# Moving a stage's decays, low part and maskings behind the first group's routing

**Profile.** One profiled execution on the slowest core, in us unless ns is written; L12 is line 12 of the kernel. 1 busy time (PEld: TensorE's weight loads), 2 busy tenths in 40 slices (PEclk: granted clock), 3 DMA queues, 4 the chain that ended last, 5 costly groups with the idle time before them and its releaser, 6 DMA issues.

```text
span 183.6 us, 4213 instructions
## 1 busy us (share of the span) xinstructions
PE 160.8 (88%) x1657; PEld 86.2 (47%) x1668; DVE 125.7 (68%) x334; ACT 81.4 (44%) x119; POOL 74.2 (40%) x106
## 2 busy tenths in 40 slices
PE   7956799599999999999999999999999998978820
PEld 2512544236634456346347546899775631211200
DVE  4889799979668999696447543634666578958610
ACT  0486971744242662423452124000075459986900
POOL 3468882886020051200072007002877057875440
PEclk9999999999999999999999999999999999999975
DMA  2998999000346003360299999995999957989570
GB/s 93 253 335 310 397 366 219 3 14 0 114 130 220 4 0 110 134 220 4 42 254 361 355 379 354 351 384 176 274 323 342 400 171 230 353 309 370 228 327 0
DMA packets 32179, 40.90 MB, mean 223 GB/s; under 512 B 6592, under 2 KB 24160, under 8 KB 32160
## 3 DMA queue, kind: packets, MB, share of 16 engines
q1 hardware_dynamic: 27464, 27.55, 46.2%
q0 software_dynamic: 3968, 12.98, 19.8%
q10 hardware_dynamic: 728, 0.10, 0.3%
HBM read 27.96 MB, written 12.66 MB: 221 GB/s over the span
## 4 chain that ended last, share of the span: by engine, by line
PE 52%; DMA 15%; DVE 9%; ACT 6%; issue 5%; POOL 5%; SPq 4%; ACTq 1%; DVEq 0%
PE duo L1234 19%; PE duo L1392 8%; DMA y_rows<-wb 7%; PE duo L1243 6%; DMA u_lo<-in_lora_b_t 5%; ACT hid L630 3%; DMA turns<-y_rows,yrow_sb 3%; PE duo L1209 3%; PE duo L1185 3%; PE duo L1413 2%; PE duo L1194 2%; PE duo L1173 2%; POOL ph L582 2%; POOL tables L593 2%; ACT hid L730 2%
## 5 line engine op out<-in xcount | busy, mean ns | idle before, releaser
L730 ACT ACTIVATE hid<-duo 128x1024 f32<-128x1024 f32 x31 | 30.1, 1021 | 28.7 <-PE duo L1413 27.7
L1234 PE MATMUL duo<-c_hi,wb 128*128 128x512 f16 x128 | 41.5, 379 | 0.6
L561 POOL TENSOR_TENSOR u_lo<-u,u_hi 128x512 bf16<-128x512 f32 x15 | 17.3, 1171 | 55.5 <-ACT u_hi L656 55.5
L630 ACT ACTIVATE hid<-duo,bias_h 128x512 f32<-128x512 f32 x32 | 19.8, 690 | 17.7 <-PE duo L1173 17.7
L1234 PEld LDWEIGHTS duo<-c_hi,wb 128*128 128x128 f16 (+1 forms) x128 | 12.5, 98 | 16.5 <-issue 3.4
L1234 PE MATMUL duo<-c_lo,wb 128*128 128x512 bf16 x53 | 20.1, 379 | 0.0
L966 DVE SCALAR_TENSOR_TENSOR u<-duo,bb_col,u 128x512 f32<-128x512 f32 x16 | 11.4, 746 | 9.2 <-PE duo L1243 9.2
L1413 PE MATMUL duo<-tmask,c_t 32*128 32x512 f16 (+1 forms) x192 | 13.2, 377 | 4.2 <-DVE tmask L1120 2.3
L656 ACT CAST u_hi<-u 128x512 f16<-128x512 f32 x16 | 9.7, 624 | 14.5 <-DVE u L966 14.4
L1424 PE MATMUL duo<-hid,down_sb 128*32 128x512 f32 x120 | 16.0, 605 | 0.0
L493 POOL DMA_INDIRECT w_raw<-in_w_sess,row_w x12 | 12.9, 1072 | 7.2 <-DVE row_w L776 4.1
(11 more groups left out here) (213 smaller groups left out, 304.7 us busy)
## 6 DMA issues: line engine op xcount, KB each, us to landing
x_sb<-in_x SPq DMA_DIRECT2D x16, 256.0 KB, 7.4
u<-in_x_steps SPq DMA_DIRECT2D x4, 1024.0 KB, 7.7
x_rows<-u SPq DMA_DIRECT2D x8, 512.0 KB, 5.6
x_sb<-k_rev SPq DMA_DIRECT2D x16, 256.0 KB, 5.6
toep<-k_rev SPq DMA_DIRECT2D x8, 256.0 KB, 5.1
y_rows<-c_hi SPq DMA_DIRECT2D x4, 512.0 KB, 5.8
toep<-in_w_base_t SPq DMA_DIRECT2D x1, 1024.0 KB, 8.0
ph<-k_rev SPq DMA_DIRECT2D x4, 256.0 KB, 6.4
```

What stands on the lines that cost most here:

```text
L561: nc.gpsimd.tensor_tensor(u_lo[:, i, :, b], u[:, g % 2, i], u_hi[:, i, :, b], ALU.subtract).then_inc(s_ul, 1)
L630: nc.scalar.activation(hid0[:, (4 * m + r) % 8, :], cond_banks(m)[r][:, :], ACT.Gelu, bias=bias_h[:, 4 * m + r:4 * m + r + 1]).then_inc(s_ ...
L730: nc.scalar.activation(hid1[:, 2 * v % 8:2 * v % 8 + 2, :], ps_u(v)[:, :, :], ACT.Gelu).then_inc(s_ug, 1)
L1234: mm(acc[:, :], w[:, k, P * i:P * (i + 1)], c[:, g % 2, k, :], start=(k == 0 and w is wb_hi and c is c0_hi), stop=False, skip_group_check= ...
```

**Starting point.**

| | before |
|---|---|
| median of 3 runs | 186.96 us (184.22 to 188.09) |
| profiled execution, its own time | 185.51 us |
| span of its profile | 183.6 us |
| PE busy | 160.8 us (88%) |
| DVE busy | 125.7 us (68%) |
| ACT busy | 81.4 us (44%) |
| POOL busy | 74.2 us (40%) |

**Computes.**

```python
def _get_kernel(log_dt, C, log_A_real, A_imag, length):
    Cc = C[..., 0] + 1j * C[..., 1]
    dt = jnp.exp(log_dt)
    A = -jnp.exp(log_A_real) + 1j * A_imag
    dtA = A * dt[:, None]
    P = dtA[:, :, None] * jnp.arange(length, dtype=jnp.float32)
    Cs = Cc * (jnp.exp(dtA) - 1.0) / A
    return 2.0 * jnp.einsum('hn,hnl->hl', Cs, jnp.exp(P)).real

base = xf @ W_base.T + b_base                      # first block's linear layer
rw, sel = jax.lax.top_k(xf @ W_router.T, TOP_K)    # routing, softmax of the two
w = jnp.einsum('tk,tke->te', jax.nn.softmax(rw, axis=-1), jax.nn.one_hot(sel, NUM_EXPERTS))
lora = jnp.einsum('ter,te,eor->to', jnp.einsum('td,erd->ter', xf, A), w, B) * SCALING
```

**Patch.** On VectorE the decays of the kernel move from between the first group's masked products and `route_second` to behind `turned_lo`; the maskings of session weights 6 and 7 move from ahead of the first routing to behind `route_second`; the low part of b moves behind the first `route_weights`; masks 8 and 9 and weights 8 to 11 move to later places in the same group. On ScalarE a one-element Gelu follows the sines, and in the first group the high parts come before the tanh. On GpSimd the products of C with the pole are formed ahead (`kernel_residues`), and the gain chain is shorter. On TensorE `kernel_factors` moves behind the last base products of the first group.

```diff
@@ -526,34 +526,38 @@
                 then(G.tensor_tensor(inv, inv, t1, ALU.add))
                 G.tensor_scalar(inv, inv, 0.5, None, ALU.mult).then_inc(s_kpo, 1)
 
+            def kernel_residues():
+
+                pool.wait_ge(s_kci, 16)
+                lo = slice(0, C)
+                cr, ci = kc[lo, :, 0], kc[lo, :, 1]
+                then(G.tensor_tensor(nr[lo], cr, ar[lo], ALU.mult))
+                then(G.tensor_tensor(t1[lo], ci, ai[lo], ALU.mult))
+                then(G.tensor_tensor(nr[lo], nr[lo], t1[lo], ALU.add))
+                then(G.tensor_tensor(ni[lo], cr, ai[lo], ALU.mult))
+                then(G.tensor_tensor(t1[lo], ci, ar[lo], ALU.mult))
+                then(G.tensor_tensor(ni[lo], ni[lo], t1[lo], ALU.subtract))
+
             def kernel_gain():
 
                 pool.wait_ge(s_kb, 1)
-                pool.wait_ge(s_kci, 16)
                 pool.wait_ge(s_ke, 1)
                 lo = slice(0, C)
                 zr, zi = kq[:, 0, :], kq[:, 1, :]
                 ei = zi[lo]
-                cr, ci = kc[lo, :, 0], kc[lo, :, 1]
+                G.tensor_tensor(nr[lo], nr[lo], inv[lo], ALU.mult)
+                G.tensor_tensor(ni[lo], ni[lo], inv[lo], ALU.mult)
                 then(G.tensor_tensor(zi, ex, ksin[:, 0, :], ALU.mult))
                 then(G.tensor_tensor(sq, ksin[:, 1, :], ksin[:, 1, :], ALU.mult))
                 then(G.tensor_tensor(sq, sq, exm2, ALU.mult))
                 G.tensor_tensor(zr, sq, ex, ALU.add)
                 then(G.tensor_tensor(er[lo], sq[lo], em1[lo], ALU.add))
-                then(G.tensor_tensor(nr[lo], cr, er[lo], ALU.mult))
-                then(G.tensor_tensor(t1[lo], ci, ei, ALU.mult))
-                then(G.tensor_tensor(nr[lo], nr[lo], t1[lo], ALU.subtract))
-                then(G.tensor_tensor(ni[lo], cr, ei, ALU.mult))
-                then(G.tensor_tensor(t1[lo], ci, er[lo], ALU.mult))
-                then(G.tensor_tensor(ni[lo], ni[lo], t1[lo], ALU.add))
-                then(G.tensor_tensor(t1[lo], nr[lo], ar[lo], ALU.mult))
-                then(G.tensor_tensor(er[lo], ni[lo], ai[lo], ALU.mult))
-                then(G.tensor_tensor(t1[lo], t1[lo], er[lo], ALU.add))
-                then(G.tensor_tensor(sq[lo], nr[lo], ai[lo], ALU.mult))
-                then(G.tensor_tensor(er[lo], ni[lo], ar[lo], ALU.mult))
-                then(G.tensor_tensor(sq[lo], sq[lo], er[lo], ALU.subtract))
-                G.tensor_tensor(kq[lo, 2, :], t1[lo], inv[lo], ALU.mult)
-                G.tensor_tensor(kq[lo, 3, :], sq[lo], inv[lo], ALU.mult).then_inc(s_k4, 1)
+                G.tensor_tensor(t1[lo], nr[lo], er[lo], ALU.mult)
+                then(G.tensor_tensor(sq[lo], ni[lo], ei, ALU.mult))
+                G.tensor_tensor(kq[lo, 2, :], t1[lo], sq[lo], ALU.add)
+                G.tensor_tensor(ar[lo], nr[lo], ei, ALU.mult)
+                then(G.tensor_tensor(em1[lo], ni[lo], er[lo], ALU.mult))
+                G.tensor_tensor(kq[lo, 3, :], em1[lo], ar[lo], ALU.subtract).then_inc(s_k4, 1)
 
             def result_lo(g, i):
                 pool.wait_ge(s_uf, KC * g + i + 1)
@@ -566,6 +570,7 @@
             kernel_poles()
             for i in range(8, 14):
                 session_weights(i)
+            kernel_residues()
             kernel_gain()
             for i in range(14, NG):
                 session_weights(i)
@@ -689,6 +694,7 @@
             gelu(2, 3)
             nc.scalar.copy(b_hi[:, :], b_t).then_inc(s_wh, 1)
             kernel_turns()
+            nc.scalar.activation(tiny[:, :], bias_h[0:1, 0:1], ACT.Gelu)
             for g in range(NT - 1):
                 m = 2 * g + 2
                 if g == 2:
@@ -699,9 +705,12 @@
                     turned_hi(g)
                     gelu(m + 1, 0)
                 else:
-                    spread(g)
+                    if g == 1:
+                        spread(g)
                     for j in range(2):
                         cond_hi(2 * m + j)
+                    if g == 0:
+                        spread(g)
                     gelu(m + 1, 0)
                     turned_hi(g)
                 for r in range(1, 4):
@@ -1011,10 +1020,6 @@
             cond_lo(2)
             cond_lo(3)
             V.tensor_tensor(wb_lo[:, 2:4, :], wb_t[:, 2:4], wb_hi[:, 2:4, :], ALU.subtract).then_inc(s_wbl, 1)
-            for n in range(6, 8):
-                weights(n)
-            dve.wait_ge(s_wh, 3)
-            V.tensor_tensor(b_lo[:, :], b_t, b_hi[:, :], ALU.subtract).then_inc(s_wl, 1)
             for n in range(4, 6):
                 steps_mask(n)
             dve.wait_ge(s_bb, 16)
@@ -1023,18 +1028,21 @@
                 route_first(g)
                 for j in range(2):
                     cond_masked(2 * m + j)
-                if g == 0:
-                    kernel_decays()
                 if g == 2:
                     kernel_upper()
                 route_second(g)
+                if g == 0:
+                    for n in range(6, 8):
+                        weights(n)
                 for j in range(2):
                     cond_lo(2 * m + j)
                 route_weights(g)
                 if g == 0:
                     for n in range(6, 8):
                         steps_mask(n)
-                if g < 2:
+                    dve.wait_ge(s_wh, 3)
+                    V.tensor_tensor(b_lo[:, :], b_t, b_hi[:, :], ALU.subtract).then_inc(s_wl, 1)
+                if g == 1:
                     for n in range(2 * m + 4, 2 * m + 6):
                         steps_mask(n)
                 if g == 1:
@@ -1045,8 +1053,10 @@
                 turned_lo(g)
                 if g == 1:
                     doubled(2)
-                if g < 2:
-                    for n in range(2 * m + 4, 2 * m + 8 - 2 * g):
+                if g == 0:
+                    kernel_decays()
+                if g == 1:
+                    for n in range(2 * m + 4, 2 * m + 6):
                         weights(n)
                 result(g, 0)
                 if g == 2:
@@ -1058,11 +1068,13 @@
                     result(g, 1)
                     result(g, 2)
                 if g < NT - 2:
-                    for n in range(2 * m + 6, 2 * m + 8):
+                    for n in range(2 * m + 4 + 2 * g, 2 * m + 8):
                         steps_mask(n)
                 for j in range(2):
                     cond_lo(2 * (m + 1) + j)
                 if g == 0:
+                    for n in range(2 * m + 4, 2 * m + 8):
+                        weights(n)
                     kernel_bases()
                 if g == 1:
                     for n in range(14, NG):
@@ -1326,8 +1338,6 @@
                     linear_lora(g, 2)
                     linear_base(g, 3, (0,))
                     turned(m + 1)
-                    if g == 0:
-                        kernel_factors()
                 else:
                     kernel_lags()
                     low_rank_turned(g)
@@ -1340,6 +1350,8 @@
                 linear_base(g, 3, (1, 2, 3))
                 if g == 2:
                     turned(m + 1)
+                if g == 0:
+                    kernel_factors()
                 linear_lora(g, 3)
             for i in range(2):
                 low_rank(NT - 1, i)
```

**Outcome.** Run time went up by 1.5%.

The changed kernel takes 187.52 us, the kernel before 185.18 us (medians of 22 executions each): a ratio of 1.0147, 95% interval 1.0124 to 1.0169. It is slower, by 1.5%.

What follows compares the result with a forecast made beforehand. VectorE's in-order queue was taken to bound 24 to 35 us, then TensorE's chain of waits to about 113 us. The 2.2 us gained by 36 us carries through: 186.96 - 2.2 = 184.8 us, between 182.4 and 187.2.

Steps and rivals of the forecast that it cites:

- The forecast's base: The time of the kernel before, taken as 186.96 us, from which 2.2 us was subtracted to give 184.8 us.
- the decays, the low part and the two maskings: VectorE work (2.03, 0.69, 0.41 us) taken from ahead of or within the first group's routing; 2.2 us gained by 36 us.
- VectorE has slack behind it: Behind the routing, VectorE absorbs 2.7 us of decays and low part of b; fifth `first` some 2.2 us earlier.
- the 1.51 us: Time two of the four masks, now ahead of the low parts of C, took in that stretch on VectorE.
- a table load taken off: Gelu table loaded early on ScalarE; with high parts ahead of the tanh, keeps ScalarE from becoming the limit; no separate size.
- The rival named for a loss (187.5 us): Four slow masks before C's low parts plus late factors stalling TensorE return some 2.7 us; no chance of its own.
- late factors: Part of the rival: factors coming late would also stall TensorE; with slow masks, some 2.7 us return.

**Why the prediction was wrong.**

The forecast was 184.8 us (182.4 to 187.2), 2.2 us faster; the kernel got 2.3 us slower, 187.52 us. Two losses outside the sum are the main cause, 1.9 us each when taken away alone: the masking of session weight 8 on VectorE, which lasts until GpSimd has finished three of its instructions, and a late start that comes with the one-element Gelu on ScalarE. Putting the four maskings back alone gave 185.60 us, leaving the Gelu out alone gave 185.61 us, and both together gave 182.50 us, against 185.2 us before.

The forecast's base was off too: 186.96 us, a median of three executions, where 22 gave 185.18 us. The same gain of 2.2 us from there makes 183.0 us, and the kernel with both losses taken away took 182.50 us.

- **That VectorE's queue bounds the stretch from 24 to 35 us, and that the decays, the low part and the two maskings are worth 2.2 us by 36 us: right.** The gain was 2.63 us in the trace after, counted from the late start, and 2.46 us in the kernel with both losses removed, which started like the kernel before.
- **That VectorE has slack behind it, so that the fifth `first` (the input products of the fifth pair on TensorE) comes 2.2 us earlier: the step that failed.** The moved work fitted by its durations, but durations aren't the price of an instruction whose neighbour on GpSimd is in its way. The decays (six small VectorE operations of the convolution kernel) went later, so GpSimd's gain chain (small products of the convolution kernel) went later (39.61 us instead of 30.97 us), so three 16-bit low parts of the result, 1.1 us each, stood back to back on GpSimd from 46.65 us on, and the four maskings had been moved to just there. The first took 4.25 us instead of 0.24 us, and TensorE waited 2.21 us. With the Gelu left out, so that the start was nearly that of the kernel before, the transposes of the weighted low-rank part still came 2.25 us earlier and the fifth `first` 0.05 us later: this stall alone takes back the whole gain. That GpSimd is what the masking waits for rests on times: in each of the three kernels that have the maskings there it ended 0.06 us after the third low part, and with the maskings put back the first product of the squares, which then stood in that place, took 2.71 us instead of 0.21 us and ended just after it; no run moved GpSimd's low parts. The trace before held the sign: of two masks that took 1.51 us together one took 0.35 us and the other 1.13 us, and the other stood beside one of GpSimd's low parts (42.88 to 44.08 us) and ended 0.15 us after it. I read the 1.51 us as a slow rate of masks and didn't ask what made one of them slow.
- **That the start is the same in both: not said, but assumed.** The change touches no instruction before 24 us, and still the loads lagged between 5 and 10 us (DMA share 0.81 against 1.01), the first Gelu came at 11.25 us instead of 8.78 us, and TensorE ran at 1.2 GHz for some 10 us. Added alone to the kernel before, the one-element Gelu gave 187.15 us against 185.16 us. It makes such executions frequent and not certain: with it alone six of ten had a mean granted clock under 0.97, without it two of 25. I counted it as a gain, as a table load taken off; those loads lay in ScalarE's idle time and were worth nothing: without the Gelu they came back at 29.68 and 31.20 us at no visible cost.
- **The rival named for a loss (187.5 us)** hit the time by accident, from a base that was 1.8 us too high. It had VectorE's instructions slowed in that stretch, which is the right kind of cause, but named the masks, which took 1.51 us for all four, and late factors, for which TensorE did not wait.

What the runs don't show is how an instruction that runs at 29 us makes loads lag at 7 us. The engines' instructions are the same there. In the three traces whose first Gelu came at 11.25 us or later, SyncE's four loads of x took 2.83 to 3.29 us to issue instead of 1.93 us, and the loads queued behind them followed late; with the second bias loaded earlier they took 1.94 us and the clock fell all the same, so this is a sign of the late start and not its cause. A one-element copy at the same point gave 185.89 us against 185.23 us, a ratio of 1.0018 (0.9970 to 1.0066), which doesn't decide it. With the Gelu the tanh needs no table of its own, so 3 tables are loaded instead of 4, and what else that moves in the built program was not tried.

The Trainium skill, in "SBUF — State Buffer", section "SBUF: two separate sides", says that VectorE and GpSimd share one pair of ports to SBUF under an exclusive lock: of a GpSimd operation and a VectorE operation that needs the pair, the one that starts first holds it for its whole instruction, and the other waits. This case's traces agree that VectorE waits, and show a longer wait than for one instruction: the masking began at 45.83 us, during a gather's issue on GpSimd and before the first low part (46.65 us), and ended behind a memset and all three low parts, 4.25 us later. Which of these five instructions held it is not shown; in the kernel before, two maskings took their usual 0.41 us together beside a gather's issue (at 24.19 us, the issue from 23.24 to 25.09 us). Nor does any run show whether a masking, with one input in SBUF, needs the pair. The same section of the Trainium skill also counts a VectorE operation with two SBUF inputs among those that wait while GpSimd reads SBUF; the product of the squares (a step of the convolution kernel's tables) did, 2.71 us instead of 0.21 us.

**What to carry to other kernels.**

Before moving work into a neighbour's slack, lay GpSimd's queue beside VectorE's for the new times: a late input makes GpSimd's work pile up, and a 0.24 us VectorE instruction that reads and writes SBUF can then take as long as the whole pile (4.25 us here), while one that reads PSUM did not show it (an addition from PSUM kept its 0.75 us beside such a pile). Look at the opening of the trace even when nothing there was edited: DMA share, first dependent instruction and granted clock of the first 25 us tell in one row each whether two traces start alike. A trace is one execution, so compare the mean granted clock over all of them before calling a start a property of the build, and take the base of a forecast from more than three. And test each small rider of a change alone; here one element of Gelu cost 1.9 us, nearly what the whole reordering was to bring.

**What was not expected of the hardware.**

A build that differs in one ScalarE instruction at 29 us had its DMA share from 5 to 10 us fall from 1.01 to 0.73 in the profiled executions, and its median granted clock over the executions from 0.985 to 0.963. One idle time of TensorE in the opening, 1.79 us in front of a `second` (the second product of a pair) for which it had not waited in the kernel before, went along with some 10 us at the lower clock, in which a `second` took 1.96 us instead of 1.09 us. Idle time there does not tell the two kinds apart by itself: in the kernel after without the Gelu TensorE was busy for even less of 10 to 15 us (2.19 against 2.39 us), with an idle time of 1.63 us, and the clock stayed at its upper level. And VectorE need not get its turn between back-to-back instructions of GpSimd: in all five kernels that hold the decays' new place it waited until the third of three had ended (some 4.25 us for a masking in three of them, 2.71 us for the product of the squares in two), though in the kernel before a mask got in between two of them (1.13 us). What decides that is not shown.
